# Retention with k and x turned by DMA transposes, in steps of three successive pairs

## What was changed

- From the second sequence of a core on, k of each pair is turned by a DMA transpose out of the buffer of k into that of the turned k (128 KB each), and a tile of normalized x by one into its place (256 KB each); SyncE issues both. The first sequence keeps the matmuls.
- A call of `retention(s, p)` now does the state product of pair p-1, the y of pair p-2 and the scores of pair p, one after the other, at one place per half unit. Before, the parts of a pair stood between the projections in two places per half unit.
- v has three buffers instead of two. ScalarE, VectorE and GpSimd take their evacuations and state updates in an order that fits the new steps.

The core of the diff:

```diff
+        vt2 = S("vt2", [128, 1024], BF16)
...
-        vt = [ha[:, 7168 + 1024 * i:7168 + 1024 * (i + 1)] for i in range(2)]
+        vt = [ha[:, 7168:8192], ha[:, 8192:9216], vt2[:]]
...
+            def transpose_k(s, p):
+                pg = NP * s + p
+                e.wait_ge(k_ev, pg + 1)
+                e.dma_start_transpose(out=ktm[p % 2].rearrange("p (b n) -> p b n", b=4),
+                                      in_=kh[p % 2]).then_inc(kt_in[p % 2], 16)
+
+            def transpose_x(n, mt):
+                c = n % NC4
+                e.wait_ge(aff, 4 * n + mt + 1)
+                e.dma_start_transpose(
+                    out=xn[:, 4096 * c:4096 * (c + 1)].rearrange("p (k t) -> p k t", k=8)[
+                        :, :, 128 * mt:128 * (mt + 1)],
+                    in_=xtm[mt % 2][:]).then_inc(xn_in[mt], 16)
...
                 if (kind, b) == ("v", 0):
+                    n = 4 * a + 3
                     for mt in range(4):
-                        load_x(("ln", 4 * a + 3), mt)
-                    for mt in range(4):
-                        load_x(("res", 4 * a), mt)
+                        load_x(("ln", n), mt)
+                    if a > 0:
+                        for p in range(28):
+                            if p == 12:
+                                transpose_x(n, 0)
+                                transpose_x(n, 1)
+                            if p == 14:
+                                transpose_x(n, 2)
+                                transpose_x(n, 3)
+                            if p == 20:
+                                for mt in range(4):
+                                    load_x(("res", 4 * a), mt)
+                            transpose_k(a, p)
+                    else:
+                        for mt in range(4):
+                            load_x(("res", 4 * a), mt)
+                if (kind, b) == ("v", 1) and a > 0:
+                    for p in range(28, NP):
+                        transpose_k(a, p)
+                if kind == "gu" and 6 <= b < 10 and f_ln_chunk(a) is not None:
+                    transpose_x(f_ln_chunk(a), b - 6)
...
-                if 4 * n + mt >= 2:
-                    e.wait_ge(x_pe, 8 * n + 2 * mt - 2)
+                if n < NC4 or (n == NC4 and mt < 2):
+                    if 4 * n + mt >= 2:
+                        e.wait_ge(x_pe, 8 * n + 2 * mt - 2)
+                elif mt < 2:
+                    e.wait_ge(xn_in[mt + 2], 16 * (n - 4))
+                else:
+                    e.wait_ge(xn_in[mt - 2], 16 * (n - 3))
...
-                e.activation(vt[u % 2][:, 512 * i:512 * (i + 1)], pb[i][:], AF.Copy).then_inc(v_ev, 1)
+                e.activation(vt[ug % 3][:, 512 * i:512 * (i + 1)], pb[i][:], AF.Copy).then_inc(v_ev, 1)
...
-            def ret_ts(s, p):
-
-                pg = NP * s + p
-                e.wait_ge(k_ev, pg + 1)
+            def ret_t(s, p):
+
+                e.wait_ge(k_ev, p + 1)
+                e.wait_ge(t_ev, p)
                 k = kh[p % 2]
                 for b in range(4):
                     m = e.matmul(pb[3][:, 128 * b:128 * (b + 1)], k[:, 128 * b:128 * (b + 1)], ident[:],
                                  start=True, stop=True)
                 m.then_inc(t_pe, 1)
+
+            def ret_kv(s, p):
+                pg = NP * s + p
+                if s == 0:
+                    e.wait_ge(t_ev, p + 1)
+                else:
+                    e.wait_ge(kt_in[p % 2], 16 * ((pg - NP) // 2 + 1))
+                e.wait_ge(st_ev, 4 * pg)
+                v = vt[(pg // 2) % 3]
+                for b in range(4):
+                    m = e.matmul(pb[4][:, 128 * b:128 * (b + 1)], ktm[p % 2][:, 128 * b:128 * (b + 1)],
+                                 v[:, 256 * b + 128 * (p % 2):256 * b + 128 * (p % 2) + 128],
+                                 start=True, stop=True)
+                m.then_inc(kv_pe, 1)
+
...
+            def ret_s(s, p):
+
+                pg = NP * s + p
+                e.wait_ge(k_ev, pg + 1)
                 e.wait_ge(q_ev, pg + 1)
                 e.wait_ge(s_ev, 2 * pg)
...
+            def retention(s, p):
+
+                if 1 <= p <= NP:
+                    ret_kv(s, p - 1)
+                if p >= 2:
+                    ret_cross(s, p - 2)
+                if s == 0 and p < NP:
+                    e.wait_ge(x_ev, x_done)
+                    ret_t(s, p)
+                if p >= 2:
+                    ret_inner(s, p - 2)
+                if p < NP:
+                    ret_s(s, p)
...
-                    if g == 0 and s + c > 0:
-                        e.wait_ge(x_ev, 8 * (4 * s + c))
+                    xi = None if n is None or s > 0 or g < 2 else 4 * (g - 2)
+                    if g == 0 and s > 0:
+                        for mt in range(4):
+                            e.wait_ge(xn_in[mt], 16 * (4 * s + c - 3))
+                    elif g == 0 and c > 0:
+                        e.wait_ge(x_ev, 8 * c)
...
-                        ret_kv(s, 2 * u - 1)
-                        ret_y(s, 2 * u - 2)
...
-                    e.wait_ge(t_ev, 2 * ug)
-                    e.wait_ge(x_ev, x_done)
-                    ret_ts(s, 2 * u)
+                    retention(s, 2 * u)
                     e.wait_ge(q_ev, 2 * ug + 1)
                     proj_qk("k", s, 2 * u + 1, 2, k_pe)
-                    ret_kv(s, 2 * u)
-                    if u > 0:
-                        ret_y(s, 2 * u - 1)
...
-                                if tile == 0:
-                                    e.wait_ge(t_ev, NP * (s + 1) - 1)
-                                    e.wait_ge(x_ev, x_done)
-                                    ret_ts(s, NP - 1)
-                                elif tile == 2:
-                                    ret_kv(s, NP - 1)
-                                    ret_y(s, NP - 2)
-                                elif tile == 5:
-                                    ret_y(s, NP - 1)
+                                if tile == 1:
+                                    retention(s, NP - 1)
+                                elif tile == 4:
+                                    retention(s, NP)
+                                elif tile == 7:
+                                    retention(s, NP + 1)
...
-                            if n is not None and t == 1 and 12 <= fm < 20:
-                                if fm > 12:
-                                    e.wait_ge(x_ev, x_done)
-                                transposes(n, fm - 12, base + 3)
-                                x_done += 1
```

More of the change, by code:

```diff
@@ L151, in build_nc @@
         a_st = sem("a_st")
+        kt_in = [sem(f"kt_in{i}") for i in range(2)]
+        xn_in = [sem(f"xn_in{i}") for i in range(4)]
         staged_gu = [sem(f"staged_gu{i}") for i in range(NW)]
@@ L395, in gpsimd_program @@
                     if u > 0:
-                        state(s, 2 * u - 1)
+                        state(s, 2 * u - 2)
                     if s == 0 and u < 3:
                         cast(3 * u + 4)
-                    state(s, 2 * u)
+                    if u > 0:
+                        state(s, 2 * u - 1)
                     if n is not None and g == 2:
@@ L402, in gpsimd_program @@
                         ln_apply(n, 3)
+                state(s, NP - 2)
                 state(s, NP - 1)
@@ L460, in scalar_program @@
                     n = a_ln_chunk(s, c)
-                    xi = None if n is None or g < 2 else 4 * (g - 2)
+                    xi = None if n is None or s > 0 or g < 2 else 4 * (g - 2)
                     evac_v(s, u, 0)
-                    if u > 0:
-                        evac_t(s, 2 * u - 1)
-                    evac_v(s, u, 1)
                     if xi is not None:
                         evac_x(n, xi, 3)
-                    if u > 0:
-                        evac_y(s, 2 * u - 2)
+                    evac_v(s, u, 1)
+                    if s == 0 and u > 0:
+                        evac_t(s, 2 * u - 1)
+                    if u > 1:
+                        evac_y(s, 2 * u - 3)
                     if xi is not None:
@@ L472, in scalar_program @@
                         evac_x(n, xi + 2, 3)
-                    evac_t(s, 2 * u)
+                    if s == 0:
+                        evac_t(s, 2 * u)
                     if u > 0:
-                        evac_y(s, 2 * u - 1)
+                        evac_y(s, 2 * u - 2)
                     if xi is not None:
@@ L480, in scalar_program @@
                 for f in range(NC4 * s, NC4 * s + NC4):
-                    n = f_ln_chunk(f)
                     i = f % NC4
@@ L490, in scalar_program @@
                             if fm == 0:
-                                evac_t(s, NP - 1)
-                            elif fm == 1:
+                                if s == 0:
+                                    evac_t(s, NP - 1)
+                                evac_y(s, NP - 3)
+                            elif fm == 2:
```

(106 more changed lines are left out.)

## The computation

```python
xn = layernorm(x)                                   # no weights
q, k, v = (heads(xn @ w.T) for w in (wq, wk, wv))   # [B, 16, 2048, 64]
D = where(i >= j, gamma[h] ** (i - j), 0)
y = ((q @ k.T) * D) @ v
y = (y - mean(y, (time, column))) * rsqrt(var + 1e-5) * gn_w + gn_b   # per sequence and head
h = silu(xn @ w_gate.T / 127) * (xn @ w_up.T / 127)                   # 3072 hidden columns
out = x + y @ wo.T + h @ w_down.T / 127
```

## Where the time went without the edit

| | |
|---|---|
| median of 3 runs | 3227.32 us (3225.34 to 3227.62) |
| the profiled execution: its time / its span | 3227.38 us / 3225.8 us |
| spans of the 8 cores | 3214.6 to 3225.8 us, granted TensorE clock 0.988 to 0.991 |
| TensorE matmul busy | 3106.4 us, 96% of the span |
| VectorE / ScalarE / GpSimd busy | 1025.0 (32%) / 532.8 (17%) / 432.2 us (13%) |
| chain that ended last | TensorE 91%, DMA 3%, VectorE 2%, issue 2% |
| DMA | 499.86 MB in 81970 packets, mean 155 GB/s |

### Its profile

How to read it: one execution, slowest core, us unless ns; L and a number is a source line. 1 busy time by engine, 2 the same in 40 slices (tenths; PEclk the granted TensorE clock), 3 DMA queues, 4 the chain that set the end, 5 groups by cost and what they waited for, 6 DMA issues and landing times.

```text
span 3225.8 us, 48831 instructions; the slowest of 8 cores (3214.6 to 3225.8 us)
## 1 busy us (share of the span) xinstructions
PE 3106.4 (96%) x18102; PEld 1589.5 (49%) x18440; DVE 1025.0 (32%) x1972; ACT 532.8 (17%) x895; POOL 432.2 (13%) x562
## 2 busy tenths in 40 slices
PE   6779999999999999999999999999999999999998
PEld 4445444444456544444456644444445664444443
DVE  5546211212166512021236641212215662111120
ACT  2222101102022211020112220201011221011010
POOL 3222300000022120000012230000001223000000
PEclk9889999999999999999999999999999999999999
DMA  9979564546500345465540134655542024545461
GB/s 265 188 118 151 190 209 172 207 171 232 183 16 15 131 156 196 181 224 181 199 143 28 40 142 147 234 184 194 200 179 92 27 80 144 200 161 200 157 205 57
DMA packets 81970, 499.86 MB, mean 155 GB/s; under 512 B 9936, under 2 KB 10576, under 8 KB 35536
## 3 DMA queue, kind: packets, MB, share of 16 engines
q1 hardware_dynamic: 71568, 442.19, 39.7%
q0 software_dynamic: 10176, 54.53, 8.1%
HBM read 477.81 MB, written 60.82 MB: 167 GB/s over the span
## 4 chain that ended last, share of the span: by engine, by line
PE 91%; DMA 3%; DVE 2%; issue 2%; another core or an unknown queue 1%; POOL 1%; SPq 0%; ACT 0%; DVEq 0%; POOLq 0%; ACTq 0%
PE pb L872 40%; PE pb L928 27%; PE pb L717 12%; PE pb L708 6%; DMA sb_yt<-wa 2%; DMA sb_xt<-x 2%; PE pb L767 1%; PE pb L735 1%; PE pb L697 1%; PE pb L726 1%; PE pb L762 1%; PE pb L745 1%; DVE sb_st L505 0%; DVE sb_ut L564 0%
## 5 line engine op out<-in xcount | busy, mean ns | idle before, releaser
L872 PE MATMUL pb<-sb_xn,sb_ring 128*128 128x512 bf16 x6010 | 1334.4, 379 | 7.5 <-issue 0.6
L872 PEld LDWEIGHTS pb<-sb_xn,sb_ring 128*128 128x128 bf16 x6144 | 596.9, 98 | 704.7
L928 PE MATMUL pb<-sb_ring,sb_ha 128*128 128x512 bf16 x3011 | 665.0, 379 | 3.2
L621 DVE SCALAR_TENSOR_TENSOR sb_ha<-pb,sb_silu 128x512 bf16<-128x512 f32 x384 | 265.5, 691 | 984.8 <-PE pb L872 984.8
L487 ACT ACTIVATE sb_silu<-pb 128x512 bf16<-128x512 f32 x384 | 229.5, 598 | 1628.0 <-PE pb L872 1628.0
L928 PEld LDWEIGHTS pb<-sb_ring,sb_ha 128*128 128x128 bf16 x3072 | 300.5, 98 | 362.5
L717 PE MATMUL pb<-sb_xn,sb_ring 128*128 128x512 bf16 x1924 | 460.5, 386 | 13.9 <-issue 10.5
L649 DVE TENSOR_TENSOR sb_xt<-pb,sb_xt 128x512 f32<-128x512 f32 x128 | 79.5, 683 | 821.4 <-PE pb L928 821.4
L717 PEld LDWEIGHTS pb<-sb_xn,sb_ring 128*128 128x128 bf16 x2048 | 192.5, 99 | 213.6 <-issue 12.0
L708 PE MATMUL pb<-sb_ring,sb_xn 128*128 128x256 bf16 x2048 | 248.2, 275 | 4.5 <-ACT sb_xn L450 3.3
L422 POOL DMA_DIRECT2D out<-sb_xt x64 | 35.0, 547 | 1471.9 <-DVE sb_xt L649 1469.8
(11 more groups left out here) (54 smaller groups left out, 1235.5 us busy)
## 6 DMA issues: line engine op xcount, KB each, us to landing
sb_ring<-s_gu SPq DMA_DIRECT2D x192, 1024.0 KB, 5.8
sb_ring<-s_wd SPq DMA_DIRECT2D x96, 1024.0 KB, 5.2
sb_xt<-x SPq DMA_DIRECT2D x128, 512.0 KB, 9.1
sb_ring<-s_wo SPq DMA_DIRECT2D x32, 1024.0 KB, 5.2
out<-sb_xt POOLq DMA_DIRECT2D x64, 512.0 KB, 9.8
sb_ring<-s_a SPq DMA_DIRECT2D x18, 1024.0 KB, 5.0
s_gu<-wgu POOLq DMA_DIRECT2D x12, 1024.0 KB, 16.6
sb_yt<-wa SPq DMA_DIRECT2D x8, 1024.0 KB, 20.8
```

Source lines behind the costliest of these rows:

```text
L621: e.scalar_tensor_tensor(ha[:, 512 * fm:512 * (fm + 1)], pb[4 * (i % 2) + (2 * fm + 1) % 3][:], INV127 * INV127, silu[fm % 2][:], ALU.mult ...
L872: m = e.matmul(pb[base + tile % 3][:], wt[:, o:o + 128], xn_at(i, kc), start=kc == 0, stop=kc == 7)
L928: m = e.matmul(pb[bank + mt][:], lhs, wt[:, 512 * k8:512 * (k8 + 1)], start=kc == 0, stop=kc == 31)
```

## A guess before measuring

TensorE was taken to bound the kernel: 3227 us less 67 us of removed turnings and waits, plus 12 us at sequence starts, gives 3172 us. The range was 3147 to 3230 us, 8 times in 10.

## On the chip

Run time went down by 0.92%.

The changed kernel takes 0.9908 of the time of the kernel before (95% interval 0.9892 to 0.9925), which is 3198 us against 3227.3 us: 0.92% faster, where 1.7% was forecast. The ratio compares executions in which both dies ran at the same clock; two of four executions of the changed kernel had one die slowed and are left out, and the other two took 3196.7 and 3198.8 us.

What follows compares the result with a forecast made beforehand.

Steps and rivals of the forecast that it cites:

- TensorE bounds the kernel: Whole kernel: TensorE 96% busy, on the chain of waits for 91% of the span; time removed comes off the end unless a wait replaces it.
- The sum to be removed, 67 us: TensorE, sequences two to four: k turnings 31 us, x turnings about 33 us and their own waits 3 us go.
- 31 us to k: TensorE, sequences two to four: 96 turnings of k removed at 0.32 us each, 31 us.
- 33 us of turnings: TensorE, sequences two to four: 96 half-tile turnings of x removed, about 33 us, scaled from k by time per matmul.
- 3 us of waits: TensorE after the first sequence: the turnings' own waits are small, counted as 3 us removed.
- The transposes fit in steady state: SyncE queue: a k tile's bytes need under 1 us, against 6.8 us for half a unit.
- The feared case of transposes far slower than a plain load: Projections, sequences two to four: 10 us per k tile, 320 instead of 216 us each, ending near 3470 us; slower outcome 0.18.
- the cost at the start of a sequence: Sequences two to four: four x loads queue ahead; first k tile lands near 891, wanted near 887; 4 us each, 12 us.
- The first sequence, counted as nothing: First sequence: the reordering within it was counted as costing or gaining nothing.

## Review

### Why the prediction was right or wrong

Forecast were 3172 us, in a range from 3147 to 3230; measured were 3198 us, a gain of 29 us. The main cause of the gain: from the second sequence on TensorE no longer turns x, and no longer waits for GpSimd to deliver x to it. With x alone turned by DMA (k by TensorE, the new steps kept) the kernel took 0.9869 of the time before, less than the 0.9908 of the whole change; with the new steps and every turning on TensorE it took 1.0012. Turning k by DMA as well adds nothing as the change places it (with k alone by DMA: 1.0003), because the first k tile of each sequence stands behind the x loads and the output stores that these wait for. With only those four loads asked for later, the kernel went from 0.9908 to 0.9814.

In what follows a projection stage is one of the sequences two to four, in the mean of the cores. It took 221.3 us before and 211.7 us after the change, 220.3 us with the new steps alone, 210.0 us with x alone by DMA, and 203.6 us with both by DMA and the loads later.

- TensorE bounds the kernel, so time taken off it comes off the end: right. With k and x turned by DMA and the queue order mended, TensorE was busy for all of the 203.1 us of a projection stage on core 2, and in the mean of the cores that stage was 17.7 us shorter than before (221.3 to 203.6).
- The sum to be removed, 67 us, came out in total by luck, since its parts were wrong in opposite directions: k was put too high and the wait for x too low. Without the new wait the three projection stages lose 3 x 17.7 = 53 us and the three feed-forward stages 3 x 4.5 = 14 us, together 67. I had given 31 us to k, at 0.32 us a turning. That was read from the start of the turning to the start of the next set of matmuls; in the new steps a turning costs only (210.0 - 203.6)/32 = 0.20 us, so k is worth 19 us. The new steps alone shortened the unit (two pairs of heads in one chunk) from 13.52 to 13.30 us, which the sum did not have, but they lengthened the wait for x, so that 1.0 us a stage was left (221.3 to 220.3), and a feed-forward stage became 1.0 us longer.
- x was given 33 us of turnings and 3 us of waits. Against the kernel with the new steps alone, the x half is worth (220.3 - 210.0) x 3 in the projection stages and (561.3 - 555.9) x 3 in the feed-forward stages, together 47 us. A half tile costs 0.22 us in a feed-forward stage (the matmuls that follow it start 0.22 us after it), less than the 0.35 us I had charged, so the 96 turnings make 21 us. The rest is the wait for x in the projection stage: 5.7 us in the new steps, and TensorE then runs on a lower clock for some microseconds. Even the kernel before had 3.2 us of it in each of the three sequences, 9.6 us in all, where I counted 3; and I counted nothing for the clock behind it.
- The transposes fit in steady state: right. A k tile lands in 2.4 us, and half a unit is 6.4 us. The feared case of transposes far slower than a plain load did not come.
- The term that was most clearly off is the cost at the start of a sequence, 4 us each and 12 us in all. It measured (211.7 - 203.6) x 3 = 24 us. The mechanism was the one named, x loads ahead of the first k tile on one queue; its size was off in three places. On the slowest core the tile was wanted earlier: in the new steps the first state product stands right behind the v projection of the second unit, which TensorE had done 14.5 us after the start of the stage, where I had taken 17.3 us from the old order. It came later: the output stores that SyncE waits for took 12.5 instead of 9.3 us, so the k tile landed 23 us after the start instead of 21. And the wait of 8.76 us pulled the clock down, so that the next 24 matmuls took 6.45 instead of 5.35 us.
- The first sequence, counted as nothing: its projection stage ended 8.4 us later on the slowest core (317.8 against 309.4 us) and 6 us later in the mean. It keeps its matmuls. The longest wait of TensorE there, for the normalized x, ended 5.8 us later on the slowest core (232.7 against 226.9 us); x loads ahead of it land 31 to 73 us after their issue, beside the staging of the weights, as they did before (32 to 75 us). That the steps cause the delay is not shown: four other kernels with the new steps in them had means from 303.0 to 317.2 us, where the kernel before had 305.3. So these microseconds stay open.

Together, in the mean of the cores, the projection stages give 3 x (211.7 - 221.3), the feed-forward stages 3 x (555.8 - 560.3), the first projection stage +6.1 and the last feed-forward stage +0.6, which is -36 us; the slowest core, which the metric takes, gained 29 us.

### What to carry to other kernels

A transfer that replaces engine work must be priced where it stands in its queue: what its issuer waits for before it, and what bytes go ahead of it, above all at the start of a stage, where the first consumer comes early. Moving four loads, and the issuer's wait for the stores before them, behind two small transfers was worth 24 us in the stages here, nearly as much as the whole change. And try the halves of a change apart: here one half carried the gain, and the other ate into it until its order was mended.

### What the runs showed of the hardware

A wait of TensorE costs more than its length. On core 5 of the changed kernel the granted clock around the wait for the first k tile of a sequence was (columns: stretch, its length, busy us and count of TensorE, weight loads, VectorE, ScalarE, GpSimd, then the granted clock, the DMA share, GB/s):

```profile
884.00:888.40 4.40, 4.39 (x37) 3.33 (x34) 1.42 (x3) 0.60 (x1) 0.00 (x0) 1.00 1.02 326
888.40:897.10 8.70, 0.00 (x0) 0.00 (x0) 0.00 (x0) 0.60 (x1) 0.00 (x0) 0.80 1.00 276
897.10:900.00 2.90, 2.85 (x17) 1.37 (x18) 1.75 (x5) 0.00 (x0) 0.60 (x1) 0.50 0.02 6
900.00:903.00 3.00, 3.00 (x15) 1.27 (x14) 1.53 (x3) 0.00 (x0) 0.81 (x2) 0.92 0.00 0
903.00:912.00 9.00, 9.00 (x94) 6.37 (x94) 5.46 (x12) 1.79 (x3) 1.41 (x2) 1.00 0.14 30
```

The clock was full before the wait, fell during it, stood at half (1.2 of 2.4 GHz) when work came back, and was full again by 903. Over the 8 cores the first waits for k make 143 us in 24 sequences, 6.0 us each, and the projection stage lost 8.1 us against the kernel in which the loads stand later. So about 2 us per wait went behind it: from the first state product of a sequence to the second it took 8.1 us in the mean, and 5.8 us where no wait stood before. The Trainium skill ("TensorE: Matmul & The Clock Gate", Part 1) says that the gate which follows the array's activity passes either half or all of the clock and nothing between. The 0.50 and 1.00 of these rows agree; 0.80 and 0.92 are means of stretches in which it changed, and no trace of this case has a clock record other than 0.5 and 1.0.

A DMA transpose of 128 KB inside the core's own memory landed in 2.4 us and one of 256 KB in 3.2 us in the projection stage; over all 48 on core 5, most of them issued among the weight loads of the feed-forward stages, the median of the 256 KB ones was 6.2 us. By the first two, 128 KB more cost 0.8 us, so an estimated 1.6 us of the 2.4 us does not go with the bytes. The Trainium skill ("DMA: Bandwidth & Descriptors", Latency and other measured facts) gives 261 GB/s as the effective rate of a DMA transpose, measured on one kernel with a non-contiguous middle dimension, by which the bytes of 128 KB would take an estimated 0.5 us; no run here shows that rate for a single tile. With the 144 transposes there are 102,912 more packets under 512 B (112,848 against 9,936) for 25 MB more. The median 1 MB load of gate and up weights went from 5.8 to 6.5 us, and the feed-forward stages still became shorter by 4.5 us, so no cost of this traffic shows there.
